# Two late weight loads, a later start of ScalarE's mixing and an earlier LayerNorm in a three-block transformer kernel

## The chip, the cores and the metric

The kernel runs on the 8 cores of one Trainium2 chip. Every core runs the same program on its own data: two sequences of 2048 rows with 1024 columns, out of 16. No core talks to another. A time is the device time in microseconds (us) of the slowest core for one execution; lower is better. A core has TensorE (PE, matmuls, with PEld for its weight loads), VectorE (DVE), ScalarE (ACT), GpSimd (POOL) and SyncE (SP), each with its own list of instructions that it works off in order, and 16 DMA engines that all of them share.

## The reference

A feed-forward block (FFN), a linear attention block and the same FFN again, each ahead of a residual sum:

```python
x = x + 0.5 * ffn(layernorm(x), W_r, W_k, W_v, mu_r, mu_k)
x = x + attn(layernorm(x), qkv_w, qkv_b, gate_w, gate_b, ln_g, ln_b)
x = x + 0.5 * ffn(layernorm(x), W_r, W_k, W_v, mu_r, mu_k)

def ffn(x, ...):          # x_prev: x shifted by one row, zeros in front
    xr = mu_r * x + (1 - mu_r) * x_prev
    xk = mu_k * x + (1 - mu_k) * x_prev
    return sigmoid(xr @ W_r.T) * (square(relu(xk @ W_k.T)) @ W_v.T)

def attn(x, ...):
    xn = layernorm(x) * ln_g + ln_b
    q, k, v = split(xn @ qkv_w + qkv_b)
    k = elu(k * sigmoid(xn @ gate_w + gate_b)) + 1;  q = elu(q) + 1
    return (tril(q @ k.T) @ v) / (sum(q * cumsum(k)) + 1e-6)
```

## The kernel before, in words

**Tiles.** A core's 4096 rows are cut into 8 tiles of 512 rows, a tile into 4 blocks of 128. The program passes 24 positions p: 0 to 7 are the first FFN (on x, its result in y1s), 8 to 15 attention (y1s to y2s), 16 to 23 the second FFN (y2s to y). Position 15 is the last tile of the second sequence in attention, position 16 the first tile of the second FFN. `prepared_at(m)` says at which position the LayerNorm of tile m is worked out: one ahead in attention and for positions 1 and 17, two ahead otherwise.

**One tile's way in.** SP loads a block of x into one of three buffers xp (L323; a load waits until the normalize that read the buffer is done). VectorE takes its statistics (`v_stats`, L541, L543), GpSimd makes the reciprocal deviation of it with two small instructions (`pool_rstd`, L390, L393), VectorE writes the normalized block in bf16 to xn (`v_normalize`, L552). Four transposes by DMA, issued by SP (L337), turn xn into xT (columns on the partitions); they wait for `v_carry`, the copy of the last column of the tile before (L581), and each for its block of xn. The semaphore d_xT counts them. The last of the three xp buffers needed, block 2 of the tile after next, is loaded by SP behind these four transposes.

**Mixing.** The k mixes (i = 0 to 7) and r mixes (8 to 15) make xk and xr from xT. ScalarE scales the shifted xT into one of two buffers u32 (`act_mix`, L446; the first waits for d_xT, number m waits until VectorE has done mix m - 2), VectorE adds the rest (`v_mixing`, L588).

**One FFN tile on TensorE.** Three phases of 8 groups of 8 matmuls: K (L215; output k), R (L223), V (L223). The 8 PSUM banks go round: R's group g takes the bank of K's group g, V's that of R's, the next tile's K that of V's. A bank comes free when ScalarE has read K (Relu L461, then Square L464) or R (Tanh L470), and for V when VectorE has read it into prod (L631; L638 adds two of them to the residual block xr). In the first and second FFN the k mixes for the next tile stand between the tanhs on ScalarE, and on VectorE between the statistics and the product phase. In the product phase VectorE does per block two products, two r mixes and one sum.

**Attention.** Phases G and K in turn, Q (all L215), V (L223), QK (L276), then AV and the denominator (L292, L303), on the tiles of the sequence so far. The transposed input is multiplied by ln_g and ln_b first, four chunks on VectorE (L595, v_xa), four on ScalarE (L453, act_xa), in place in xT. ScalarE copies QK's off-diagonal groups out of PSUM (L511). At position 15 it does the first two k mixes for position 16 behind the copy of group j = 4, and two more behind each of the next three; the copies of j = 5 to 11 so stand behind the first mix and its wait for d_xT. AV's groups wait for those copies.

**Weights.** GpSimd loads all weights with a conversion from f32 to bf16, 2048 KB as landed for a whole one. Those of the first FFN lie in RB, those of attention in RA, loaded by halves during positions 0 to 6 (L401) right behind a `pool_rstd`. Those of the second FFN replace attention's in RA (L397), W_k behind ("K", 15, 7), W_r too, W_v behind ("Q", 15, 7).

The kernel as profiled, where the change and the steps of the prediction touch it:

Of the kernel before, what the change touches and what calls it, by code (L numbers as in the profile page):

```python
# [89 lines left out]
def build_program():  # L90
# [118 lines left out]
                if cc == 7:  # L209
                    banks.done(op, ("K", 0, jc))  # L210

    def pe_wx(t, key, w, jc, act):
        ps = banks.take(t, key)
        for cc in range(8):
            op = t.matmul(out=ps[:], lhsT=w[:, cc, jc * 128:(jc + 1) * 128], rhs=act[:, cc, :],  # L215
                          start=(cc == 0), stop=(cc == 7))
        banks.done(op, key)
# [31 lines left out]
    def pe_attn(t, p):  # L249
        a = p - NT  # L250
        ti = a % NTS
        nj = 4 * ti + 4
        xa = xT[:, :, X0:X0 + TT]
        if a == 0:
            t.wait_ge(d_w["w_g"], 32)
            t.wait_ge(d_w["w_k"], 32)
        t.wait_ge(v_xa, 4 * a + 4)
        t.wait_ge(act_xa, 4 * a + 4)
        for jc in range(8):
            pe_wx(t, ("G", p, jc), wa["g"], jc, xa)  # L260
            pe_wx(t, ("K", p, jc), wa["k"], jc, xa)
        if a == 0:
            t.wait_ge(d_w["w_q"], 32)
        for jc in range(8):
            pe_wx(t, ("Q", p, jc), wa["q"], jc, xa)
        if a == 0:
            t.wait_ge(d_w["w_v"], 32)
        for g in range(8):
            pe_xw(t, ("V", p, g), wa["v"], g, xa)
        t.wait_ge(v_kt, 8 * a + 8)  # L270
        t.wait_ge(v_qt, 8 * a + 8)
        for j in itertools.chain(range(4 * ti, nj), range(4 * ti)):
            lo = max(0, j - 4 * ti) * 128
            ps = banks.take(t, ("QK", p, j))
            for cc in range(8):
                op = t.matmul(out=ps[:, lo:TT], lhsT=KT[:, cc, j * 128:(j + 1) * 128],  # L276
                              rhs=qT[:, cc, lo:TT], start=(cc == 0), stop=(cc == 7))
            banks.done(op, ("QK", p, j))
        banks.evacuated(t, ("V", p, 7))
        for b in range(4):  # L280
            pe_av(t, p, ti, b)
            if b == 0:
                pe_den(t, p, ti)
# [120 lines left out]
    def gpsimd_program(g):  # L404
# [12 lines left out]
        for n in range(1, NPOS):  # L417
            pool_rstd(g, n)
            for i in {2: (0,), 3: (1,), 4: (2,), 5: (3, 4), 6: (5,), 7: (6,), 8: (7,)}.get(n, ()):
                load_w_half(g, ("w_g", "w_k", "w_q", "w_v")[i // 2], i % 2)  # L420
            if n == 2 * NT:
                for name, last in (("w_fk", ("K", n - 1, 7)), ("w_fr", ("K", n - 1, 7)),
                                   ("w_fv", ("Q", n - 1, 7))):
                    banks.wait(g, last)
                    load_w(g, name, wf2[name[3:]], d_w2[name])


    def act_first_xt(s, k):
# [27 lines left out]
    def act_ffn(s, p):  # L456
# [9 lines left out]
        for g in range(8):  # L466
            if f % NT:
                banks.evacuated(s, ("V", p - 1, g))
            ps = banks.wait(s, ("R", p, g))
            op = s.activation(out=th[:, g, :], in_=ps[:], func=AF.Tanh, scale=0.5)  # L470
            banks.release(op, ("R", p, g))
            if mixes and prepared_at(n) < p and 2 <= g < 6:
                act_mix(s, n, 2 * (g - 2))
                act_mix(s, n, 2 * (g - 2) + 1)
        if mixes:
            for i in range(8 if prepared_at(n) < p else 0, 16):
                act_mix(s, n, i)
# [120 lines left out]
    def v_ffn(v, p):  # L598
# [12 lines left out]
        if later:  # L611
            v_stats(v, m, 1)
            v_stats(v, m, 2)
        if mixes:
            banks.wait(v, ("K", p, 7))
            for i in range(8):
                v_mixing(v, n, i)
        elif n < NPOS:
            v_affine(v, n)
        if later:  # L620
            for b in range(3):
                v_normalize(v, m, b)
        if mixes:
            banks.wait(v, ("R", p, 7))
        for b in range(4):
# [196 lines left out]
```

## Time and profile before

| what | value |
|---|---|
| time before, median of 3 runs | 1457.55 us (1449.27 to 1589.32) |
| time of the profiled execution | 1451.7 us |
| its span, slowest core (core 3) | 1450.2 us |
| spans of the 8 cores | 1441.8 to 1450.2 us |
| TensorE busy | 1367.9 us, 94% |
| VectorE busy | 841.2 us, 58% |
| ScalarE busy | 600.3 us, 41% |
| GpSimd busy | 116.8 us, 8% |
| DMA | 196.22 MB, mean 135 GB/s |

The span is the time from the first to the last instruction; the execution's own time is 1.5 us above it. Busy shares are means over stages of different kinds, so what an edit is worth must be read in its own stage: from TensorE's waits, and from what releases them. The rows follow below.

### The profile page before, as it was taken

The page shows a single profiled execution, that of the slowest core. Times are in us where ns is not written, and L with a number is a line of the kernel's source. Part 1 is how long each engine was busy: PE and PEld are TensorE (multiplying, and loading weights), DVE is VectorE, ACT ScalarE, POOL GpSimd, SP SyncE. Part 2 cuts the span into 40 slices and gives each one's busy share as a digit, 9 for nine tenths or more (in the row PEclk, how much of TensorE's full clock was granted, in tenths as well). Part 3 has the DMA queues.
Part 4 walks back from the last instruction along what each step waited for, and adds up shares of the span by engine and source line. Part 5 has one row for each costly group of instructions (what it writes and reads, how often), then busy time and mean ns, then how long its engine had stood idle before and what let it go on. Part 6 is the DMA issues. An engine that isn't in the chain of part 4 may idle for free.

```text
span 1450.2 us, 20748 instructions; the slowest of 8 cores (1441.8 to 1450.2 us)
## 1 busy us (share of the span) xinstructions
PE 1367.9 (94%) x6608; PEld 624.1 (43%) x6608; DVE 841.2 (58%) x1406; ACT 600.3 (41%) x980; POOL 116.8 (8%) x215
## 2 busy tenths in 40 slices
PE   4859999899999999999999999999959999999998
PEld 2323444344444444444444444444424444444443
DVE  6375567655567655627227674724615677766652
ACT  3354545455523432324114232422324466665552
POOL 2100111011001010101001010100100011100000
PEclk9979999999999999999999999999989999999999
DMA  8856685676833333330230515122582666656531
GB/s 160 171 162 185 167 224 159 206 189 175 216 133 88 117 88 116 88 115 29 60 117 30 175 59 146 32 71 102 104 158 98 180 187 200 180 173 204 155 121 74
DMA packets 141322, 196.22 MB, mean 135 GB/s; under 512 B 102432, under 2 KB 102432, under 8 KB 139552
## 3 DMA queue, kind: packets, MB, share of 16 engines
q1 hardware_dynamic: 138624, 173.66, 39.5%
q0 software_dynamic: 2592, 21.23, 8.7%
q8 instruction: 55, 0.90, 0.3%
q14 instruction: 51, 0.42, 0.1%
HBM read 141.65 MB, written 50.33 MB: 132 GB/s over the span
## 4 chain that ended last, share of the span: by engine, by line
PE 70%; SPq 8%; DVE 8%; DMA 7%; issue 4%; ACT 2%; DVEq 0%; POOL 0%; ACTq 0%; POOLq 0%
PE ps L215 31%; PE ps L223 25%; SPq L337 8%; PE ps L292 8%; PE ps L276 6%; DMA xp<-x 4%; DVE xr L638 2%; DVE RC L588 2%; DVE RB L631 2%; DVE bst L541 1%; ACT RC L446 1%; DMA RB<-w_fk 1%; DMA xT<-xn 1%; ACT RC L470 1%; DVE xn L552 1%
## 5 line engine op out<-in xcount | busy, mean ns | idle before, releaser
L215 PE MATMUL ps<-xT,RA 128*128 128x512 bf16 x1536 | 332.8, 379 | 2.5 <-ACT xT L453 2.5
L446 ACT ACTIVATE RC<-xT,cder 128x512 f32<-128x512 bf16 x256 | 177.2, 721 | 259.9 <-DVE RC L588 150.4
L588 DVE SCALAR_TENSOR_TENSOR RC<-xT,cols_s,RC 128x512 bf16<-128x512 bf16 x256 | 185.5, 748 | 82.7 <-ACT RC L446 82.7
L215 PEld LDWEIGHTS ps<-xT,RA 128*128 128x128 bf16 x1536 | 150.1, 98 | 184.2 <-issue 3.4
L541 DVE BATCH_NORM_STATS2 bst<-xp 128x6 f32<-128x512 f32 x186 | 119.2, 683 | 151.4 <-DMA xp<-x 97.9
L491 ACT ACTIVATE RC<-ps,cder 128x512 f32<-128x512 f32 x64 | 44.2, 690 | 222.3 <-PE ps L215 222.2
L292 PE MATMUL ps<-RB,RC 128*128 128x512 bf16 x544 | 121.3, 382 | 15.6 <-ACT RC L511 15.6
L390 POOL TENSOR_SCALAR vare<-mv 128x1 f32<-128x1 f32 x96 | 35.1, 366 | 1235.7 <-DVE mv L543 1235.4
L223 PE MATMUL ps<-RB 128*128 128x512 bf16 x512 | 116.5, 387 | 14.3 <-ACT RC L470 14.2
L215 PE MATMUL ps<-RC,RB 128*128 128x512 bf16 x448 | 102.0, 384 | 19.8 <-DVE RB L631 19.4
L276 PE MATMUL ps<-RC,RB 128*128 128x512 bf16 (+3 forms) x640 | 119.0, 347 | 0.0
L223 PE MATMUL ps<-RB,RC 128*128 128x512 bf16 x512 | 114.4, 385 | 4.2 <-DMA RB<-w_fr 4.2
L631 DVE SCALAR_TENSOR_TENSOR RB<-RC,ps 128x512 f32<-128x512 f32 x128 | 87.5, 684 | 46.2 <-PE ps L223 33.9
L223 PE MATMUL ps<-RA,RB 128*128 128x512 bf16 x512 | 111.8, 379 | 0.0
L223 PE MATMUL ps<-RA,RC 128*128 128x512 bf16 x512 | 111.8, 379 | 0.0
L223 PE MATMUL ps<-RA,xT 128*128 128x512 bf16 x512 | 111.8, 379 | 0.0
L215 PE MATMUL ps<-RC,RA 128*128 128x512 bf16 x512 | 111.8, 379 | 0.0
L470 ACT ACTIVATE RC<-ps 128x512 f32<-128x512 f32 x128 | 73.3, 591 | 48.9 <-PE ps L223 48.9
L511 ACT CAST RC<-ps 128x512 bf16<-128x512 f32 x48 | 27.8, 586 | 150.7 <-PE ps L276 150.7
L461 ACT ACTIVATE RB<-ps 128x512 f32<-128x512 f32 x128 | 75.2, 587 | 33.9 <-PE ps L215 29.7
L292 PEld LDWEIGHTS ps<-RB,RC 128*128 128x128 bf16 x544 | 52.7, 98 | 78.8 <-issue 18.6
L464 ACT ACTIVATE RB<-RB 128x512 bf16<-128x512 f32 x128 | 80.8, 632 | 11.7
(62 smaller groups left out, 1178.2 us busy)
## 6 DMA issues: line engine op xcount, KB each, us to landing
xr<-x SPq DMA_DIRECT2D x32, 512.0 KB, 5.8
y1s<-xr SPq DMA_DIRECT2D x32, 512.0 KB, 3.2
xp<-y1s SPq DMA_DIRECT2D x32, 512.0 KB, 3.7
xr<-y1s SPq DMA_DIRECT2D x32, 512.0 KB, 4.9
y2s<-xr SPq DMA_DIRECT2D x32, 512.0 KB, 2.9
xp<-y2s SPq DMA_DIRECT2D x32, 512.0 KB, 4.3
xr<-y2s SPq DMA_DIRECT2D x32, 512.0 KB, 5.3
y<-xr SPq DMA_DIRECT2D x32, 512.0 KB, 2.9
```

Of the source, the lines that this page charges most:

```text
L215: op = t.matmul(out=ps[:], lhsT=w[:, cc, jc * 128:(jc + 1) * 128], rhs=act[:, cc, :], start=(cc == 0), stop=(cc == 7))
L223: op = t.matmul(out=ps[:], lhsT=act[:, cc, b * 128:(b + 1) * 128], rhs=w[:, cc, h * 512:(h + 1) * 512], start=(cc == 0), stop=(cc == 7))
L276: op = t.matmul(out=ps[:, lo:TT], lhsT=KT[:, cc, j * 128:(j + 1) * 128], rhs=qT[:, cc, lo:TT], start=(cc == 0), stop=(cc == 7))
L292: op = t.matmul(out=ps[h][:], lhsT=aT[:, j, b * 128:(b + 1) * 128], rhs=Vb[:, j, h * 512:(h + 1) * 512], start=(j == 4 * ti), stop=(j == l ...
L337: sy.dma_start(out=xT[:, :, X0 + b * 128:X0 + (b + 1) * 128], in_=xn[:, b, :], transpose=True).then_inc(d_xT, 16)
L446: s.activation(out=u32[:, m % 2, :], in_=xT[:, cc, X0 - 1:X0 - 1 + TT], func=AF.Identity, scale=om[:, cc:cc + 1]).then_inc(act_u, 1)
L461: op = s.activation(out=rl32[:, jc % 2, :], in_=ps[:], func=AF.Relu)
L464: s.activation(out=kaT[:, jc, :], in_=rl32[:, jc % 2, :], func=AF.Square, scale=0.5).then_inc(act_ka, 1)
L470: op = s.activation(out=th[:, g, :], in_=ps[:], func=AF.Tanh, scale=0.5)
L541: op = v.bn_stats(out=bst[:, b, h, :], in_=x[:, h * 512:(h + 1) * 512])
L588: v.scalar_tensor_tensor(out=dst[:, cc, :], in0=xT[:, cc, X0:X0 + TT], scalar=mu[:, cc:cc + 1], in1=u32[:, m % 2, :], op0=ALU.mult, op1=AL ...
L631: op = v.scalar_tensor_tensor(out=prod[:, h, :], in0=th[:, g, :], scalar=1.0, in1=ps[:], op0=ALU.add, op1=ALU.mult)
```

## The change

`load_w_half` and the loads of the first FFN stay. The loads of W_r and W_v for the second FFN wait for d_xT of 64 times 16, that is for the four transposes of tile 16, in place of groups of attention. ScalarE's eight k mixes for the next tile move from behind tanhs 2, 3, 4, 5 to behind tanhs 4, 5, 6, 7. VectorE's normalize of three blocks moves from behind the eight k mixes to ahead of them. In every attention tile the first G group waits only for VectorE's four chunks, and for ScalarE's in its middle.

```diff
--- before.py
+++ after.py
@@ -209,9 +209,11 @@
                 if cc == 7:
                     banks.done(op, ("K", 0, jc))
 
-    def pe_wx(t, key, w, jc, act):
+    def pe_wx(t, key, w, jc, act, act_half=0):
         ps = banks.take(t, key)
         for cc in range(8):
+            if act_half and cc == 4:
+                t.wait_ge(act_xa, act_half)
             op = t.matmul(out=ps[:], lhsT=w[:, cc, jc * 128:(jc + 1) * 128], rhs=act[:, cc, :],
                           start=(cc == 0), stop=(cc == 7))
         banks.done(op, key)
@@ -255,9 +257,8 @@
             t.wait_ge(d_w["w_g"], 32)
             t.wait_ge(d_w["w_k"], 32)
         t.wait_ge(v_xa, 4 * a + 4)
-        t.wait_ge(act_xa, 4 * a + 4)
         for jc in range(8):
-            pe_wx(t, ("G", p, jc), wa["g"], jc, xa)
+            pe_wx(t, ("G", p, jc), wa["g"], jc, xa, 0 if jc else 4 * a + 4)
             pe_wx(t, ("K", p, jc), wa["k"], jc, xa)
         if a == 0:
             t.wait_ge(d_w["w_q"], 32)
@@ -419,10 +420,11 @@
             for i in {2: (0,), 3: (1,), 4: (2,), 5: (3, 4), 6: (5,), 7: (6,), 8: (7,)}.get(n, ()):
                 load_w_half(g, ("w_g", "w_k", "w_q", "w_v")[i // 2], i % 2)
             if n == 2 * NT:
-                for name, last in (("w_fk", ("K", n - 1, 7)), ("w_fr", ("K", n - 1, 7)),
-                                   ("w_fv", ("Q", n - 1, 7))):
-                    banks.wait(g, last)
-                    load_w(g, name, wf2[name[3:]], d_w2[name])
+                banks.wait(g, ("K", n - 1, 7))
+                load_w(g, "w_fk", wf2["k"], d_w2["w_fk"])
+                g.wait_ge(d_xT, 64 * n)
+                load_w(g, "w_fr", wf2["r"], d_w2["w_fr"])
+                load_w(g, "w_fv", wf2["v"], d_w2["w_fv"])
 
 
     def act_first_xt(s, k):
@@ -469,9 +471,9 @@
             ps = banks.wait(s, ("R", p, g))
             op = s.activation(out=th[:, g, :], in_=ps[:], func=AF.Tanh, scale=0.5)
             banks.release(op, ("R", p, g))
-            if mixes and prepared_at(n) < p and 2 <= g < 6:
-                act_mix(s, n, 2 * (g - 2))
-                act_mix(s, n, 2 * (g - 2) + 1)
+            if mixes and prepared_at(n) < p and g >= 4:
+                act_mix(s, n, 2 * (g - 4))
+                act_mix(s, n, 2 * (g - 4) + 1)
         if mixes:
             for i in range(8 if prepared_at(n) < p else 0, 16):
                 act_mix(s, n, i)
@@ -611,15 +613,15 @@
         if later:
             v_stats(v, m, 1)
             v_stats(v, m, 2)
+        if later:
+            for b in range(3):
+                v_normalize(v, m, b)
         if mixes:
             banks.wait(v, ("K", p, 7))
             for i in range(8):
                 v_mixing(v, n, i)
         elif n < NPOS:
             v_affine(v, n)
-        if later:
-            for b in range(3):
-                v_normalize(v, m, b)
         if mixes:
             banks.wait(v, ("R", p, 7))
         for b in range(4):
```

Three places in the instruction lists of the engines. The first is ScalarE at position 1 of the first FFN, from the last Relu and Square on; the L470 rows are the tanhs of R, the L446 rows the k mixes for position 2. Before:

```order
L464 ACTIVATE RB<-RB 128x512 [waits bank3_free]
L470 ACTIVATE RC<-ps 128x512 [waits bank4_free,bank4_full]
L470 ACTIVATE RC<-ps 128x512 [waits bank5_free,bank5_full]
L470 ACTIVATE RC<-ps 128x512 [waits bank6_free,bank6_full]
L446 ACTIVATE RC<-xT,cder 128x512 [waits d_xT,v_mix]
L446 ACTIVATE RC<-xT,cder 128x512 [waits v_mix]
L470 ACTIVATE RC<-ps 128x512 [waits bank7_free,bank7_full]
L446 ACTIVATE RC<-xT,cder 128x512 [waits v_mix] x2
L470 ACTIVATE RC<-ps 128x512 [waits bank0_free,bank0_full]
L446 ACTIVATE RC<-xT,cder 128x512 [waits v_mix] x2
L470 ACTIVATE RC<-ps 128x512 [waits bank1_free,bank1_full]
L446 ACTIVATE RC<-xT,cder 128x512 [waits v_mix] x2
L470 ACTIVATE RC<-ps 128x512 [waits bank2_free,bank2_full]
```

And with the change (L472 is the tanh, L448 the mix):

```order
L466 ACTIVATE RB<-RB 128x512 [waits bank3_free]
L472 ACTIVATE RC<-ps 128x512 [waits bank4_free,bank4_full]
L472 ACTIVATE RC<-ps 128x512 [waits bank5_free,bank5_full]
L472 ACTIVATE RC<-ps 128x512 [waits bank6_free,bank6_full]
L472 ACTIVATE RC<-ps 128x512 [waits bank7_free,bank7_full]
L472 ACTIVATE RC<-ps 128x512 [waits bank0_free,bank0_full]
L448 ACTIVATE RC<-xT,cder 128x512 [waits d_xT,v_mix]
L448 ACTIVATE RC<-xT,cder 128x512 [waits v_mix]
L472 ACTIVATE RC<-ps 128x512 [waits bank1_free,bank1_full]
L448 ACTIVATE RC<-xT,cder 128x512 [waits v_mix] x2
L472 ACTIVATE RC<-ps 128x512 [waits bank2_free,bank2_full]
L448 ACTIVATE RC<-xT,cder 128x512 [waits v_mix] x2
L472 ACTIVATE RC<-ps 128x512 [waits bank3_free,bank3_full]
```

The mix that waits for d_xT now has five tanhs ahead of it, and three pairs of mixes still stand ahead of the last three tanhs.

The second place is VectorE at the same position, from the statistics of the third block to the first product (L631 before, L633 with the change). L588 and L590 are the mixes, L552 and L554 the normalizes. Before:

```order
L541 BN_STATS bst<-xp 128x6 [waits d_xp2]
L541 BN_STATS bst<-xp 128x6
L543 BN_AGGR mv<-bst 128x2 [waits v_step]
L588 SCALAR_TENSOR_TENSOR RC<-xT,cols_s,RC 128x512 [waits bank3_full,act_u]
L588 SCALAR_TENSOR_TENSOR RC<-xT,cols_s,RC 128x512 [waits act_u] x7
L552 TENSOR_SCALAR xn<-xp,mv,rstd 128x1024 [waits d_xT,g_rstd]
L552 TENSOR_SCALAR xn<-xp,mv,rstd 128x1024 [waits g_rstd] x2
L631 SCALAR_TENSOR_TENSOR RB<-RC,ps 128x512 [waits bank3_full,bank4_free,bank4_full]
```

With the change:

```order
L543 BN_STATS bst<-xp 128x6 [waits d_xp2]
L543 BN_STATS bst<-xp 128x6
L545 BN_AGGR mv<-bst 128x2 [waits v_step]
L554 TENSOR_SCALAR xn<-xp,mv,rstd 128x1024 [waits d_xT,g_rstd]
L554 TENSOR_SCALAR xn<-xp,mv,rstd 128x1024 [waits g_rstd] x2
L590 SCALAR_TENSOR_TENSOR RC<-xT,cols_s,RC 128x512 [waits bank3_full,act_u]
L590 SCALAR_TENSOR_TENSOR RC<-xT,cols_s,RC 128x512 [waits act_u] x7
L633 SCALAR_TENSOR_TENSOR RB<-RC,ps 128x512 [waits bank3_full,bank4_free,bank4_full]
```

The three normalizes, and with them the wait for GpSimd's g_rstd of the block whose statistics were just taken, now stand between those statistics and the first mix.

The third place is GpSimd ahead of the second FFN: the last block of tile 16, the three weight loads and the first block of tile 17. Before:

```order
L390 TENSOR_SCALAR vare<-mv 128x1 [waits v_stat]
L393 TENSOR_TENSOR rstd<-vare,mhalf 128x1 [waits g_var]
L397 DMA RA<-w_fk 128x8192 [waits bank2_full]
L397 DMA RA<-w_fr 128x8192 [waits bank2_full]
L397 DMA RA<-w_fv 128x8192 [waits bank2_full]
L390 TENSOR_SCALAR vare<-mv 128x1 [waits v_stat]
L393 TENSOR_TENSOR rstd<-vare,mhalf 128x1 [waits g_var]
```

With the change:

```order
L391 TENSOR_SCALAR vare<-mv 128x1 [waits v_stat]
L394 TENSOR_TENSOR rstd<-vare,mhalf 128x1 [waits g_var]
L398 DMA RA<-w_fk 128x8192 [waits bank2_full]
L398 DMA RA<-w_fr 128x8192 [waits d_xT]
L398 DMA RA<-w_fv 128x8192
L391 TENSOR_SCALAR vare<-mv 128x1 [waits v_stat]
L394 TENSOR_TENSOR rstd<-vare,mhalf 128x1 [waits g_var]
```

Behind the wait for d_xT now stand W_r, W_v and the reciprocal deviations of tile 17.

## Rows read from the trace of the kernel before

**Rows 1.** Waits of TensorE: line, releaser, us in total, times, longest

```profile
PE ps L215 <- DVE RB L631: 19.4, 11, 15.6
...
PE ps L292 <- ACT RC L511: 15.6, 1, 15.6
PE ps L223 <- ACT RC L470: 14.2, 7, 3.7
...
PE ps L215 <- ACT xT L453: 2.5, 2, 1.3
```

**Rows 2.** Timeline, position 15: start, length, engine, instruction, count, [idle before]

```profile
1043.35 25.23 PE L276 MATMUL ps<-RC,RB 128*128 128x512 bf16 x128
...
1048.42 31.68 SPq L337 DMA_TRANSPOSE xT<-xn  x4
...
1082.11 1.34 ACT L446 ACTIVATE RC<-xT,cder 128x512 f32<-128x512 bf16 x2 [24.93 <-DMA xT<-xn]
...
1084.16 7.12 PE L292 MATMUL ps<-RB,RC 128*128 128x512 bf16 x26 [15.58 <-ACT RC L511]
```

**Rows 3.** DMA issues, 1025 to 1175: KB each, median us from issue to landing

```profile
RA<-w_fk POOLq DMA_DIRECT2D x1, 2048.0 KB, 18.9
RA<-w_fr POOLq DMA_DIRECT2D x1, 2048.0 KB, 32.6
RA<-w_fv POOLq DMA_DIRECT2D x1, 2048.0 KB, 42.6
```

**Rows 4.** Timeline of GpSimd: the issue of the second FFN's W_k

```profile
1033.66 0.60 POOL L397 DMA_DIRECT2D RA<-w_fk  x1
```

**Rows 5.** Timeline of TensorE, position 11: the AV group that answers to the last of Rows 2

```profile
724.66 5.78 PE L292 MATMUL ps<-RB,RC 128*128 128x512 bf16 x26
```

**Rows 6.** Timelines: the four transposes in positions 2, 4 and 17; ScalarE's first mix behind the last

```profile
153.00 11.73 SPq L337 DMA_TRANSPOSE xT<-xn  x4
...
242.84 17.22 SPq L337 DMA_TRANSPOSE xT<-xn  x4
...
1167.43 6.29 SPq L337 DMA_TRANSPOSE xT<-xn  x4
...
1176.63 1.34 ACT L446 ACTIVATE RC<-xT,cder 128x512 f32<-128x512 bf16 x2 [3.35 <-DMA xT<-xn]
```

**Rows 7.** Timeline of VectorE, position 1: statistics, first mixes, normalizes, first product

```profile
124.73 1.29 DVE L541 BATCH_NORM_STATS2 bst<-xp 128x6 f32<-128x512 f32 x2 [14.31 <-DMA xp<-x]
...
126.29 1.41 DVE L588 SCALAR_TENSOR_TENSOR RC<-xT,cols_s,RC 128x512 bf16<-128x512 bf16 x2
...
132.76 2.25 DVE L552 TENSOR_SCALAR xn<-xp,mv,rstd 128x1024 bf16<-128x1024 f32 x3
134.93 0.68 DVE L631 SCALAR_TENSOR_TENSOR RB<-RC,ps 128x512 f32<-128x512 f32 x1
```

**Rows 8.** Timeline of GpSimd, position 1: the reciprocal deviation behind those statistics

```profile
127.23 0.87 POOL L393 TENSOR_TENSOR rstd<-vare,mhalf 128x1 f32<-128x1 f32 x1
```

**Rows 9.** Timeline of TensorE, position 1: V's second half, then K of position 2

```profile
129.15 7.07 PE L223 MATMUL ps<-RB 128*128 128x512 bf16 x32 [2.70 <-ACT RC L470]
136.05 7.31 PE L215 MATMUL ps<-RC,RB 128*128 128x512 bf16 x32
...
147.74 3.61 PE L215 MATMUL ps<-RC,RB 128*128 128x512 bf16 x16 [0.38 <-DVE RB L631]
```

**Rows 10.** Timelines, position 17: VectorE's first product, TensorE's K of position 18

```profile
1188.39 0.68 DVE L631 SCALAR_TENSOR_TENSOR RB<-RC,ps 128x512 f32<-128x512 f32 x1
...
1194.88 13.98 PE L215 MATMUL ps<-RC,RA 128*128 128x512 bf16 x64
```

**Rows 11.** Timeline of VectorE, position 0: its first k mixes

```profile
80.59 1.42 DVE L588 SCALAR_TENSOR_TENSOR RC<-xT,cols_s,RC 128x512 bf16<-128x512 bf16 x2 [4.15 <-ACT RC L446]
```

**Rows 12.** Timeline at the start of position 9: VectorE's four chunks, TensorE's first G

```profile
470.38 1.37 DVE L595 TENSOR_SCALAR xT<-xT,cols_s 128x512 bf16<-128x512 bf16 x4
...
473.37 6.85 PE L215 MATMUL ps<-xT,RA 128*128 128x512 bf16 x31 [1.20 <-ACT xT L453]
```

## The prediction, made before the changed kernel was run

> **What bounds the kernel now.** I began with the page's busy shares: TensorE works through most of the span, so the question is where it stands still. The second view is TensorE's waits [rows 1]. Four entries matter: 19.4 us for VectorE's products (one of them 15.6 us, at position 0), 15.6 us in a single wait of AV for ScalarE's copies, 14.2 us for tanhs in seven waits, 2.5 us in two waits of attention for ScalarE's affine step. The change aims at all four. The third view is the timeline around each, which tells whether a wait is the end of a chain or only the place where a longer chain shows. The first FFN and the large wait turn out to be of different kinds.
>
> **Part 1, W_r and W_v behind the transposes.** QK of position 15 runs from 1043.35 for 25.23 us, to 1068.58. The transposes of tile 16 are issued from 1048.42 and hold SP's queue for 31.68 us; ScalarE's first mix, which waits for them, starts at 1082.11, and with it the copies behind it. So TensorE idles 15.58 us and starts AV at 1084.16 [rows 2]. At that time three weight loads are under way, issued from 1033.66 [rows 4] and landing 18.9, 32.6 and 42.6 us after issue, the last one near 1078 [rows 3]: the transposes end as the loads end. The same work without weight loads beside it takes 6.29 us of SP's queue and is seen by ScalarE 9.2 us after its start (1167.43 to 1176.63); with one or two half loads beside it SP's queue was held 11.73 and 17.22 us [rows 6].
>
> With the change only W_k is in flight, to 1052.6 (1033.66 + 18.9) at the latest. I bound the moment D at which ScalarE can mix: at best 1048.42 + 9.2 = 1057.6; at worst as at position 4, 1048.42 + 17.22 + 2.9 (from the end of the queue's 6.29 us to the mix, rows 6) = 1068.5. I take 1048.42 + 11.73 + 2.9 = 1063, since half a load beside the transposes is nearest to what is left of W_k. What D costs: from the mix at 1082.11 to the end of AV's first 26 matmuls at 1091.28 (1084.16 + 7.12) are 9.2 us. The same group undisturbed takes 5.78 us [rows 5], so without a wait it would end at 1068.58 + 5.78 = 1074.4, if D is at most 1065.2. **Gain 16.9 us** (1091.28 - 1074.36); with D at 1068.5 it is 13.6.
>
> What is late next: W_r can be issued only at D. The two loads landed 13.7 and 10.0 us after one another (differences in rows 3); 18.9 for the first and 13.7 for the second give 1063 + 32.6 = 1096. R of position 16 starts, after the gain, near 1109 (the 26 matmuls end 1074.4, then 34 us of AV and K as before the change), V at 1123. W_r has some 27 us to spare, W_v 27. GpSimd's queued deviations of tile 17 are wanted only when position 16 begins, behind D by over 30 us. The store and the xr load of position 15 now share the DMA engines with W_r and W_v; a late xr block holds back a bank that K of position 16 wants five groups later, and I cost it at nothing.
>
> The Trainium skill, "DMA: Bandwidth & Descriptors", section "Issuing engines are not separate DMA queues", says that DMAs of all issuing engines end up on the same 16 DMA engines and interleave. The 31.68 us against 6.29 us agree. By that rule the deferred loads slow the stores of position 15 just as they had slowed the transposes, which could give some of the gain back; it moves my sum by nothing unless the xr block is over 8 us late.
>
> **Part 2, ScalarE's mixes later, LayerNorm ahead of the k mixes.** Here the wait that disappears is not the bound. At position 1 VectorE stands 14.31 us for the last xp block, takes its statistics at 124.73, mixes from 126.29, normalizes from 132.76 and starts its products at 134.93 [rows 7]. TensorE's V waits 2.70 us for a tanh and ends at 136.05; K of the next tile then follows VectorE's product phase, waiting 0.38 us per pair, and ends 3.45 us (16 matmuls at the 216 ns pace of 3.45/16) behind 147.74, at 151.19 [rows 9]. So K ends at the later of "V's end + 13.8" and "first product + 16.3": 149.9 against 151.2. Making V end sooner only lets K wait longer. The product start decides, and hangs on a loop without TensorE: products 18.1 us (134.93 to the transposes at 153.00), transposes 11.7 us [rows 6], the xp load that SP issues behind them (5 us, an estimate: what the near-45 us of a tile leave), 10.2 us from statistics to products [rows 7]: 45 us, against 41.4 for three phases of 13.8. None of the edits shortens a member of that loop.
>
> The LayerNorm edit even lengthens one. The normalize of the third block needs GpSimd's reciprocal deviation, ready at 128.10 (127.23 + 0.87) [rows 8]; until now mixes filled that time. In the new order two normalizes (0.75 us each, 2.25/3) run behind the statistics, the third waits to 128.2, the mixes start at about 128.95 and the products 6.5 us later at 135.4, 0.5 us later than now. The least is nothing, if the two instructions of GpSimd finish under the two normalizes. The bound above is 0.9: GpSimd's second instruction waits for both normalizes, at 127.8, then 0.6 and 0.75 us more. Six tiles (positions 1 to 6): **+3 us**, 0 to 5.
>
> The Trainium skill, "SBUF — State Buffer", section "Who interferes with whom", says that a `tensor_scalar` of VectorE in a two-port mode and a GpSimd instruction exclude each other for an instruction's whole length. The 0.87 us of GpSimd's instruction beside VectorE's mixes shows some blocking already. By the rule the sum would hold 5 us in place of 3.
>
> At position 0 the edit helps: VectorE waits 4.15 us for ScalarE's first mix [rows 11]. The statistics are done by then; the three normalizes start when the transposes land, just before ScalarE's mix, and only 2.25 - 0.8 us of them reach beyond 80.59, so the products come **0.7 us** earlier (2.17 saved behind the mixes, 1.5 added ahead).
>
> In the second FFN the products start at 1188.39 and K at 1194.88; products may start up to 2.5 us before K (16.3 - 13.8), so there are 4 us of slack [rows 10] against at most 0.9. Later tanhs cost nothing: the last is done some 6 us before V wants it. **No change.**
>
> **Part 3, act_half.** At position 9 TensorE idles 1.20 us to 473.37; VectorE's chunks are done at 471.75 (470.38 + 1.37), before TensorE is free at 472.17 [rows 12]. Four matmuls of 0.216 us now fill 0.86 of it. Twice (positions 9 and 13): **1.7 us**.
>
> **Sum.** 1451.7 - 16.9 + 3.0 - 0.7 - 1.7 = 1435.4 us. The profiled execution lies 5.9 us under the median shown, 1457.55, and 2.4 over the fastest, 1449.27.
>
> **Rivals.** (a) *The tanh waits are real time.* If the products' start were set by ScalarE after all, all seven waits of 14.2 us vanish along with the 3 us of cost: 1435.4 - 17.2 = 1418. For it: the waits are listed as TensorE's own, and the edit is made for them. Against: the 0.38 us waits for products in K, right behind. 13%.
>
> (b) *The transposes stay slow.* Their queue is slowed by W_k and the xp loads as much as by the rest; D at 1074, half way: the gain of part 1 falls by 8.8 us, 1444. For it: the transposes of position 4, without a full load beside them, took 17.22 us. Against: W_k lands by 1052.6. 9%.
>
> (c) *The LayerNorm wait takes over, slower than before.* The third normalize waits for GpSimd, the k mixes stand behind it, ScalarE's next mixes behind those, and the last tanhs behind ScalarE. With a price e per tile it decides from (16.9 + 0.7 + 1.7)/6 = 3.2 us; at 4 us, if both GpSimd instructions are shut out by all of VectorE's neighbours in turn, the time is 1432.4 + 24 = 1456. Against: the deviation comes 1.8 us after the statistics now. 4%.
>
> (d) *The change does not do what it says:* W_r and W_v land too late, and V of position 16 waits. They would have to take over 59 us from D, against 42.6 for three loads. 2%, near 1440 to 1450.
>
> **Numbers.** The forecast holds 72%; its own range is 1431 to 1440, from the bounds of part 1 and part 2. I predict 1435. To leave out no more than 2 in 10 the range reaches to (b) and nearly to (a): 1420 to 1446. A measurement of this kernel can tell about 2% (29 us) from no change. Faster by over 2% would be under 1423 by the profile: (a) and a little of the forecast's rest, 14%. Slower by over 2%: 2%. Within: 84%.
>
> **What would show it.** In the changed trace the transposes of tile 16 should hold SP's queue for 6 to 17 us, TensorE's wait for the copies (L511 there, L513 now) be gone, and the two weights land by 1100. The tanh waits in the first FFN should shrink and the waits of K for products grow by about as much, with the tiles still 44 to 46 us apart. The 2.5 us of attention's waits should fall to about 0.8. I am wrong if the first FFN's tiles get closer together than 43 us, if they drift apart by over 2 us, or if TensorE meets a wait for W_r or W_v.

## The result and the profile after

The changed kernel takes 1436.83 us (median of 10 runs, 1434.55 at the lowest) against 1450.72 us for the kernel before on the same chip (10 runs). The ratio is 0.9905, with a 95% interval of 0.989 to 0.992: 13.8 us faster, 11.6 to 16 by the interval. One run of the changed kernel and two of the kernel before took over 100 us longer because some of the cores were slowed, and the ratios in this text leave such runs out. The forecast was 1435 us, and 16.3 us below the profiled execution. The span of the slowest core went from 1450.2 to 1435.2 us.

The cores differ by some us, so I cut each core's span at three starts of TensorE: the first matmul of R at position 1, the first of attention, the first of position 16. Means over the 8 cores of one profiled execution each, worked out from their timelines, in us:

| kernel | to R of position 1 | to attention | attention | second FFN | whole span | slowest core |
|---|---|---|---|---|---|---|
| before | 102.8 | 301.3 | 704.6 | 338.0 | 1446.7 | 1450.2 |
| changed | 101.7 | 304.9 | 686.3 | 337.9 | 1430.8 | 1435.2 |
| difference | -1.1 | +3.6 | -18.3 | -0.1 | -15.9 | -15.0 |

Attention gains, the first FFN loses, as forecast. One execution of a kernel differs from another: the kernel with the weight loads alone, below, has the FFN code of the kernel before and needs 101.8 and 300.6 us for the first two stretches. Differences of 1 or 2 us in this table are no more than that.

TensorE's waits in the changed kernel (line, releaser, us in total, times, longest) answer to [rows 1]:

```profile
PE ps L217 <- DVE RB L633: 24.8, 19, 16.1
...
PE ps L225 <- ACT RC L472: 13.4, 7, 4.4
...
PE ps L217 <- DVE xT L597: 1.3, 1, 1.3
PE ps L217 <- ACT xT L455: 0.7, 2, 0.4
```

The wait of 15.6 us for ScalarE's copies has gone. On these slowest cores waits for tanhs hardly shrank in sum, and those for VectorE's products grew from 11 times, 19.4 us, to 19 times, 24.8 us. As means over the 8 cores, from 100 to 420 us, the tanhs go from 13.5 to 11.6 us and the products from 3.4 to 10.2: the first sign that the edits in the FFN tile moved waits and removed none. The two waits of attention, 2.5 us before, have become three of 2.0 us.

Position 15 on the timeline (start, length, engine, instruction, count, idle before), beside [rows 2]:

```profile
1045.63 25.23 PE L277 MATMUL ps<-RC,RB 128*128 128x512 bf16 x128
...
1050.70 5.98 SPq L338 DMA_TRANSPOSE xT<-xn  x4
...
1061.00 1.33 ACT L448 ACTIVATE RC<-xT,cder 128x512 f32<-128x512 bf16 x2 [1.56 <-DMA xT<-xn]
1061.40 0.53 POOL L398 DMA_DIRECT2D RA<-w_fr  x1 [25.06 <-DMA xT<-xn]
...
1070.69 5.78 PE L293 MATMUL ps<-RB,RC 128*128 128x512 bf16 x26
```

The four transposes hold SP's queue for 5.98 us in place of 31.68, ScalarE mixes from 1061.00, and AV starts right behind QK (1045.63 + 25.23 = 1070.86) with no idle time. The DMA issues from 1010 to 1160 (KB each, us from issue to landing), beside [rows 3]:

```profile
RA<-w_fk POOLq DMA_DIRECT2D x1, 2048.0 KB, 16.6
RA<-w_fr POOLq DMA_DIRECT2D x1, 2048.0 KB, 16.8
RA<-w_fv POOLq DMA_DIRECT2D x1, 2048.0 KB, 27.7
```

W_r lands at 1078 and W_v at 1090, where R and V of position 16 begin at 1111 and 1125.

VectorE at position 1, beside [rows 7]:

```profile
123.18 1.29 DVE L543 BATCH_NORM_STATS2 bst<-xp 128x6 f32<-128x512 f32 x2 [16.25 <-DMA xp<-x]
...
124.75 1.54 DVE L554 TENSOR_SCALAR xn<-xp,mv,rstd 128x1024 bf16<-128x1024 f32 x2
126.80 0.81 DVE L554 TENSOR_SCALAR xn<-xp,mv,rstd 128x1024 bf16<-128x1024 f32 x1 [0.51 <-POOL rstd L394]
127.53 1.41 DVE L590 SCALAR_TENSOR_TENSOR RC<-xT,cols_s,RC 128x512 bf16<-128x512 bf16 x2
...
133.98 0.68 DVE L633 SCALAR_TENSOR_TENSOR RB<-RC,ps 128x512 f32<-128x512 f32 x1
```

From statistics to the first product are 10.80 us, before 10.20. The third normalize stands 0.51 us for GpSimd. GpSimd's two instructions there, beside [rows 8]:

```profile
124.94 0.66 POOL L391 TENSOR_SCALAR vare<-mv 128x1 f32<-128x1 f32 x1 [16.97 <-DVE mv L545]
125.76 0.93 POOL L394 TENSOR_TENSOR rstd<-vare,mhalf 128x1 f32<-128x1 f32 x1
```

And TensorE at positions 1 and 2, beside [rows 9]:

```profile
130.38 6.50 PE L225 MATMUL ps<-RB 128*128 128x512 bf16 x16 [3.12 <-ACT RC L472]
136.71 13.98 PE L217 MATMUL ps<-RC,RB 128*128 128x512 bf16 x64
...
176.51 3.61 PE L225 MATMUL ps<-RB 128*128 128x512 bf16 x16 [1.65 <-ACT RC L472]
180.94 3.61 PE L217 MATMUL ps<-RC,RB 128*128 128x512 bf16 x16 [0.82 <-DVE RB L633]
```

V now waits once, ahead of its last two groups of eight, for the tanh that stands behind the mixes. Behind the wait of 3.12 us the 16 matmuls take 6.50 us, behind the one of 1.65 us only 3.61. Busy times in two stretches around the first wait show why (length, busy us of each engine, then the granted clock PEclk):

```profile
116.00:127.00 11.00, 11.00 (x53) 4.90 (x50) 3.20 (x6) 1.82 (x3) 1.60 (x2) 1.00 0.78 225
127.00:137.00 10.00, 6.88 (x20) 2.47 (x19) 9.11 (x14) 7.24 (x12) 0.00 (x0) 0.66 0.44 157
```

Around the standstill of 3.12 us the granted clock was 0.66 of full speed, as a mean over the second stretch: TensorE had part of it at 1.2 GHz in place of 2.4. The length of a wait alone does not tell this cost: in [rows 9] 2.70 us of waiting were followed by 32 matmuls in 7.07 us, which is full pace.

### The profile page after: what moved, and what is told of

It is laid out like the page before. It is cut to its first block, busy times and chain, and to the rows that moved or that the text cites. A ratio compares the mean times of both kernels' runs of the same rounds, so it can differ in the third digit from the quotient of the medians.

```text
span 1435.2 us, 20747 instructions; the slowest of 8 cores (1427.0 to 1435.2 us)
## 1 busy us (share of the span) xinstructions
PE 1365.9 (95%) x6608; PEld 623.5 (43%) x6608; DVE 841.8 (59%) x1406; ACT 603.1 (42%) x980; POOL 119.2 (8%) x215
## 4 chain that ended last, share of the span: by engine, by line
PE 72%; DVE 7%; DMA 7%; SPq 6%; issue 4%; ACT 2%; POOL 1%; DVEq 0%; ACTq 0%; POOLq 0%
PE ps L217 31%; PE ps L225 25%; PE ps L277 8%; PE ps L293 8%; SPq L338 6%; DMA xp<-x 4%; DVE xr L640 2%; DVE RC L590 2%; DVE bst L543 1%; DVE RB L633 1%; ACT RC L448 1%; DMA RB<-w_fk 1%; DMA xT<-xn 1%; DMA xr<-x 1%; POOL rstd L394 0%
## 5 line engine op out<-in xcount | busy, mean ns | idle before, releaser
L448 ACT ACTIVATE RC<-xT,cder 128x512 f32<-128x512 bf16 x256 | 177.3, 719 | 221.1 <-DVE RC L590 154.3
L217 PEld LDWEIGHTS ps<-xT,RA 128*128 128x128 bf16 x1536 | 149.9, 98 | 184.1 <-issue 3.8
L590 DVE SCALAR_TENSOR_TENSOR RC<-xT,cols_s,RC 128x512 bf16<-128x512 bf16 x256 | 185.6, 748 | 49.1 <-ACT RC L448 49.1
L225 PE MATMUL ps<-RB 128*128 128x512 bf16 x512 | 117.5, 390 | 14.0 <-ACT RC L472 13.4
L217 PE MATMUL ps<-RC,RB 128*128 128x512 bf16 x448 | 102.7, 386 | 24.8 <-DVE RB L633 24.8
L293 PE MATMUL ps<-RB,RC 128*128 128x512 bf16 x544 | 120.0, 379 | 0.0
L225 PE MATMUL ps<-RB,RC 128*128 128x512 bf16 x512 | 111.8, 379 | 3.1 <-DMA RB<-w_fr 3.1
L633 DVE SCALAR_TENSOR_TENSOR RB<-RC,ps 128x512 f32<-128x512 f32 x128 | 87.6, 684 | 42.2 <-PE ps L225 29.9
L472 ACT ACTIVATE RC<-ps 128x512 f32<-128x512 f32 x128 | 74.2, 592 | 70.0 <-PE ps L225 70.0
L466 ACT ACTIVATE RB<-RB 128x512 bf16<-128x512 f32 x128 | 80.6, 630 | 11.7
L277 PEld LDWEIGHTS ps<-RC,RB 128*128 128x128 bf16 x640 | 60.0, 98 | 58.3
```

The lines of the kernel that those rows point to most:

```text
L225: op = t.matmul(out=ps[:], lhsT=act[:, cc, b * 128:(b + 1) * 128], rhs=w[:, cc, h * 512:(h + 1) * 512], start=(cc == 0), stop=(cc == 7))
L293: op = t.matmul(out=ps[h][:], lhsT=aT[:, j, b * 128:(b + 1) * 128], rhs=Vb[:, j, h * 512:(h + 1) * 512], start=(j == 4 * ti), stop=(j == l ...
L448: s.activation(out=u32[:, m % 2, :], in_=xT[:, cc, X0 - 1:X0 - 1 + TT], func=AF.Identity, scale=om[:, cc:cc + 1]).then_inc(act_u, 1)
L466: s.activation(out=kaT[:, jc, :], in_=rl32[:, jc % 2, :], func=AF.Square, scale=0.5).then_inc(act_ka, 1)
L590: v.scalar_tensor_tensor(out=dst[:, cc, :], in0=xT[:, cc, X0:X0 + TT], scalar=mu[:, cc:cc + 1], in1=u32[:, m % 2, :], op0=ALU.mult, op1=AL ...
L633: op = v.scalar_tensor_tensor(out=prod[:, h, :], in0=th[:, g, :], scalar=1.0, in1=ps[:], op0=ALU.add, op1=ALU.mult)
```

## The experiments

Ratios are against the kernel before on the same chip, with their 95% intervals. "Tiles" is the time of six tiles together, from R of position 1 to R of position 7, as the mean over 8 cores: 273.6 us before, 277.2 in the changed kernel.

**One part alone: the weight loads.**

```diff
 banks.wait(g, ("K", n - 1, 7)); load W_k
-W_r behind ("K", n - 1, 7), W_v behind ("Q", n - 1, 7)
+g.wait_ge(d_xT, 64 * n); load W_r; load W_v
```

> The kernel before with one edit: W_r and W_v of the second FFN wait for the transposes of tile 16. Theory (the gain of the change is this edit, the LayerNorm edit gives back about half a microsecond a tile): 16 to 17 us under the kernel before, so a little faster than the full change, by 1 to 3 us. Rival (the edits in the FFN tiles earn part of the gain): 10 us or less under before, slower than the full change.

Measured: 1436.2 us, ratio 0.9906 (0.9892 to 0.992). That is 13.6 us by the ratio (11.6 to 15.7). The rival, 10 us or less, is out. The theory missed twice: 16 to 17 us were expected, and this kernel was to be 1 to 3 us faster than the whole change, while it takes the same time. Attention went from 704.6 to 687.8 us, as the theory had it. The profiled execution, the slowest of four, had one new wait on its slowest core, at the start of attention, of a kind that no core of the kernel before or of the changed kernel has in its profile:

```profile
PE ps L215 <- ACT xT L454: 7.7, 3, 5.0
```

Two of the three waits are the known ones of 1.3 us; the third, 4.99 us, lies at 409.7 on core 4 alone and gives it a span of 1437.3 where the other seven have 1423 to 1430. What made it is open, and it can't be the reason for the whole miss: in the other three executions the slowest core has 1432 to 1435 us. Over all executions that the ratio uses the mean span fell by 15.9 us (1443.9 to 1428.1) and the slowest core's by 14.2. The profiled execution of the kernel before, from which the forecast starts, has a mean span of 1446.7 us, above each of the ten here.

**One part alone: the LayerNorm order.**

```diff
+if later: v_normalize(v, m, 0), 1, 2
 if mixes: eight k mixes
-if later: v_normalize(v, m, 0), 1, 2
```

> The kernel before with one edit: the three normalizes stand ahead of the k mixes on VectorE, ScalarE unchanged. Theory: the products start 0.5 us later per tile in positions 1 to 6 and 0.7 us earlier at position 0, so 2 to 4 us slower than before. Rival (the order is free or helps, since VectorE has idle time): no slower than before.

Measured: 1459.8 us, ratio 1.0057 (1.0043 to 1.0071): 8.3 us slower, where the theory gave 2 to 4. Tiles 280.3 us, 6.7 more than before. The products started as late as in the changed kernel (10.79 us behind the statistics), but with ScalarE's mixes still behind tanh 2, the tanh of group 4, behind two more pairs of mixes, came much later, and TensorE stood longer (position 1, core 4):

```profile
130.98 8.91 PE L223 MATMUL ps<-RB 128*128 128x512 bf16 x31 [5.71 <-ACT RC L470]
139.73 12.46 PE L215 MATMUL ps<-RC,RB 128*128 128x512 bf16 x56
```

```profile
131.00:140.00 9.00, 8.95 (x33) 3.66 (x35) 7.93 (x12) 6.41 (x11) 0.00 (x0) 0.79 0.11 43
```

After 5.71 us of idle time the granted clock over the rest of V was 0.79 in the mean. V ends at 139.73, and "V's end + 13.8" is 153.5 against 134.58 + 16.3 = 150.9 for "first product + 16.3". So here V's end does bound the tile. It does so everywhere: K of positions 2 to 7 waits for a product in none of the 48 cases (six tiles on 8 cores), where it did in 35 of 48 in the kernel before. The rival, that the order is free, is out. The theory had the later products right and the bound wrong: with this edit alone a tile is as long as TensorE's own work and its waits for tanhs.

**One part alone: ScalarE's later mixes.**

```diff
-if mixes and prepared_at(n) < p and 2 <= g < 6:   # mixes 2 * (g - 2), + 1
+if mixes and prepared_at(n) < p and g >= 4:       # mixes 2 * (g - 4), + 1
```

> The kernel before with one edit: ScalarE's k mixes behind tanhs 4 to 7 in place of 2 to 5. Theory (the products' start decides a tile of the first FFN, not the tanhs): within 1 us of before, TensorE's waits for tanh fall and its waits for products rise by as much. Rival (the tanh waits are real time): up to 14 us faster, the tanh waits gone and the others unchanged.

Measured: 1452.54 us, ratio 1.0011 (0.9997 to 1.0026): no change, as the theory had it. TensorE's waits from 100 to 420 us, core 0:

```profile
PE ps L215 <- DVE RB L631: 13.9, 18, 3.0
PE ps L215 <- ACT xT L453: 4.3, 1, 4.3
PE ps L223 <- ACT RC L470: 3.2, 2, 1.6
```

The same stretch on core 3 of the kernel before has 14.2 us for tanhs and 3.8 us for products; as means over the cores, tanhs went from 13.5 to 3.3 us and products from 3.4 to 14.3. Ten us of waits for tanhs became eleven us of waits for products. This is the plainest test of the main argument: most of the waits listed were only where a longer loop showed. Not all of them: K waits for a product in all 48 cases now, so in the 13 of before in which it did not, V's end had been the bound. They are worth little. Tiles are 271.7 us, against 273.6 before and 272.3 with the weight loads alone, where the FFN code is that of before.

**The third normalize put back behind the mixes.** The changed kernel, with

```diff
-v_normalize(v, m, 0), 1, 2; eight k mixes
+v_normalize(v, m, 0), 1; eight k mixes; v_normalize(v, m, 2)
```

> The changed kernel with the third normalize moved back behind the k mixes, the first two ahead of them, so that nothing on VectorE waits for GpSimd's reciprocal deviation there. Theory (the wait for that deviation is the price of the LayerNorm edit): 2.5 to 4 us faster than the change, statistics to products 10.2 us again. Rival (the time is lost by the mixes' own pace or by DMA): as the change.

Measured: 1431.27 us, ratio 0.9872 (0.9856 to 0.9888), by the ratios 4.8 us under the change, a little more than the 2.5 to 4 expected. Tiles 272.5. VectorE at position 1:

```profile
122.44 1.29 DVE L543 BATCH_NORM_STATS2 bst<-xp 128x6 f32<-128x512 f32 x2 [15.78 <-DMA xp<-x]
...
131.92 0.81 DVE L554 TENSOR_SCALAR xn<-xp,mv,rstd 128x1024 bf16<-128x1024 f32 x1
132.64 0.68 DVE L635 SCALAR_TENSOR_TENSOR RB<-RC,ps 128x512 f32<-128x512 f32 x1
```

10.20 us again, and the rival, that the wait for GpSimd plays no part, is out. That wait is the price of the LayerNorm edit, and costs more than half a us per tile in the end: 4.7 us over the six tiles.

**All but the LayerNorm edit.**

```diff
-v_normalize(v, m, 0), 1, 2; eight k mixes
+eight k mixes; v_normalize(v, m, 0), 1, 2
```

> The changed kernel with the normalizes put back behind the k mixes, all other edits kept. Theory (the LayerNorm edit costs its wait for GpSimd, six times about 0.6 us, and gives 0.7 to 1 us at position 0): 2 to 4 us faster than the change, like the kernel with the split LayerNorm (1431.3 us), at most 1 us slower than that. Rival (the two edits in the tile only pay together): as the change or slower.

Measured: 1433.52 us, ratio 0.9884 (0.9864 to 0.9905). By the ratios 3 us under the change, as expected, and 1.7 us above the kernel with the split LayerNorm, where at most 1 was expected; both pairs of intervals overlap, so the times alone don't settle it. Tiles of 272.9 us, against 277.2 and 272.5, point the same way: the edit as made costs, the split doesn't.

**Two normalizes in VectorE's wait for the last block.** The changed kernel, with

```diff
 v_stats(v, m, 1)
+v_normalize(v, m, 0); v_normalize(v, m, 1)
 v_stats(v, m, 2)
-v_normalize(v, m, 0), 1, 2; eight k mixes
+eight k mixes; v_normalize(v, m, 2)
```

> The changed kernel with the first two normalizes ahead of the third block's statistics, in VectorE's wait for that block, and the third behind the k mixes. Theory (a tile of the first FFN is a loop of products, transposes, the last xp load, statistics, mixes and normalizes): the loop loses 2.1 us against the change (10.8 us from statistics to products become 8.7), six times, so some 12 us faster, about 1424. Rival (TensorE or ScalarE bounds the tile): no faster than the split kernel, 1431.

Measured: 1429.86 us, ratio 0.9854 (0.9841 to 0.9868), 7.4 us under the change, not 12. Against the split kernel the intervals of the times overlap, so that it is the tiles that reject the rival: 267.3 us, 5.2 less than the split kernel and 9.9 less than the change, which is 1.65 us a tile of the 2.1 expected. Position 0 gave 1.3 us back (103.0 to R of position 1 against 101.7), where the statistics of the third block now stand behind the transposes. Shortening VectorE's part, from the last xp block to the products, shortens the tile: the loop is the bound.

**Attention's half loads moved away from the transposes.** The changed kernel, with

```diff
-pool_rstd(g, n); half loads {2: (0,), 3: (1,), 4: (2,), 5: (3, 4), 6: (5,), 7: (6,), 8: (7,)}
+pool_rstd(g, n, 0, 3)
+half loads {3: (0,), 4: (1,), 5: (2,), 6: (3, 4), 7: (5,), 8: (6,)}
+pool_rstd(g, n, 3, 4); at n == 8: half load 7
```

> The changed kernel with attention's half weight loads moved by half a position: issued behind the third block's reciprocal deviation, when the transposes have landed, in place of at their start. The last half keeps its place. Theory (the half loads slow the transposes from 6.3 to 11.7 us or more and so bound the loop): transposes take 5 to 8 us, a tile of the first FFN falls from 46 to 42 us, 15 to 22 us faster than the change. Rival (other traffic slows the transposes, or the half loads now slow the xr loads and stores as much): less than 5 us.

Measured: 1408.61 us, ratio 0.9737 (0.9701 to 0.9773). 38 us under the kernel before, 24 under the change by the ratios, a little more than the 15 to 22 expected. On all 8 cores every one of the six tiles took 41.44 us, which is three phases of 13.81; tiles 248.6. The DMA issues from 100 to 400 us, first in the changed kernel, then in this one (KB each and median us to landing; the transposes' line has the landing alone):

```profile
RA<-w_q POOLq DMA_DIRECT2D x2, 1024.0 KB, 12.7
...
xT<-xn SPq DMA_TRANSPOSE x28, 8.5
```

```profile
RA<-w_q POOLq DMA_DIRECT2D x2, 1024.0 KB, 16.3
...
xT<-xn SPq DMA_TRANSPOSE x28, 3.3
```

The same bytes are moved at another time. A transpose lands in 3.3 us in place of 8.5, a half load takes some us longer, which nobody waits for. At position 2 the four transposes hold SP's queue 5.36 us, where they took 11.73 us in [rows 6]:

```profile
182.44 5.36 SPq L338 DMA_TRANSPOSE xT<-xn  x4
```

**Both of the last two.**

```diff
+two normalizes ahead of v_stats(v, m, 2), the third behind the k mixes
+half loads behind the transposes
```

> The changed kernel with both: two normalizes in VectorE's wait and the half loads behind the transposes. Theory: TensorE's three phases of 13.8 us then bound a tile, 41.5 to 42.5 us, and the second of the two adds little: 18 to 25 us faster than the change, about 1414. Rival (the loop stays the bound): both gains add, more than 27 us; or, if the half loads collide with the xr loads, no better than with the normalizes alone.

Measured: 1408.66 us, ratio 0.9706 (0.9692 to 0.9721). By the ratios that is 29 us under the change, above the 18 to 25 expected and inside the rival's "more than 27". The tiles decide against the rival: 248.6 us again, the same as without the shorter VectorE part, so TensorE is the bound there and that part adds nothing. By its ratio it is the fastest kernel of this study, 3% under the kernel before; from the half loads alone it can't be told apart, since the intervals overlap.

**The half loads alone, on the kernel before.**

```diff
+half loads behind the transposes, as above; no part of the change
```

> The kernel before with one edit: attention's half weight loads behind the third block's reciprocal deviation, as in the kernel of 1408.6 us; no part of the change. Theory (the half loads beside the transposes are the whole reason for tiles of 45 us in the first FFN): its tiles fall to 41.4 us without the help of the change, the tanh waits vanish with them, about 25 us faster than before; AV's wait of 15.6 us stays. Rival (the later mixes are needed for it): tiles stay over 42 us and some tanh waits remain.

Measured: 1437.59 us, ratio 0.9861 (0.9786 to 0.9937), 20 us by the ratio where 25 were expected, with a wide interval that allows 9 to 31 us. The mean span of the profiled execution is 1425.0, 21.7 less than before. Tiles 250.3, 23.3 less than before: on the cores 4 to 7 all of 41.44 us, on core 0 the first 43.46 and the others 41.44. Its waits on core 2:

```profile
PE ps L215 <- DVE RB L634: 16.2, 1, 16.2
PE ps L292 <- ACT RC L514: 15.4, 1, 15.4
```

No wait for a tanh is left, with ScalarE's mixes where they always were; AV's wait stays. What made the longer tiles that are left is open. So the later mixes and the LayerNorm order were never needed for it.

**W_v of the first FFN held back at position 0.** The kernel with the half loads moved, and

```diff
+g.wait_ge(d_xp[0], 32)
 load_w(g, "w_fv", wf1["v"], d_w["w_fv"])
```

> The kernel of 1408.6 us (half loads behind the transposes) with W_v of the first FFN held back at position 0 until the xp block 2 of tile 1 has landed. Theory (at position 0 the weight loads crowd out the xp blocks, as they crowd out transposes later): the xp block lands some 8 us earlier, W_v still comes near V's start, and TensorE's 16 us wait at position 0 falls to 6 to 12 us; 4 to 9 us faster. Rival (the DMA engines are full there, what xp gains W_v loses): V of position 0 waits by as much, no change.

Measured: 1417.51 us, ratio 0.9739 (0.9645 to 0.9833). That is no change against 0.9737, but the interval is too wide to exclude the 4 to 9 us. The stage tells more: R of position 1 starts at 101.9 us, as the mean of the cores, and at 101.8 without the edit. The waits of its slowest core:

```profile
PE ps L217 <- DVE RB L637: 8.3, 1, 8.3
PE ps L225 <- DMA RB<-w_fv: 4.8, 1, 4.8
```

The wait at position 0 is halved, from 16.3 to 8.3 us. The wait for W_v takes 4.8 us of that back, and V behind it takes 16.09 us, where it took 13.97 in the changed kernel. The mean span is 1404.4 against 1402.8. The rival holds: while the first weights come in, what xp gains W_v loses.

## Why the prediction was right, point by point, and where it was off

- **Part 1, the wait of AV.** Forecast 16.9 us. Attention got 18.3 us shorter, of which the weight loads alone gave 16.8 (704.6 to 687.8). The mechanism is as told: transposes, ScalarE's first mix, copies, AV. The moment D was mis-sized: I took 11.73 us of SP's queue from a tile with half a weight load beside it, and it was 5.98; the mix came 10.3 us behind the first transpose, not 14.6. It cost nothing, as any D up to the threshold gives the same gain. What "is late next" was right: W_r and W_v landed 33 and 35 us before R and V of position 16 (1111 and 1125). The y2s store of that stretch took 4.8 us to land, before 2.9; nobody waited for it.
- **Part 2, no gain from the tanhs.** Right, and shown by the single edit (1.0011). "The product start decides" was read from position 1 and does not hold in 13 of the 48 cases of the kernel before: at position 2 of core 3 V's last 32 matmuls take 8.75 us behind a wait of 2.43 us, and K follows with no wait. The sign I gave was off in the changed kernel: the waits for tanhs shrank by 1.9 us in the mean of the cores (on the slowest, 13.4 us against 14.2), and those of K for products grew by 6.8 (3.8 to 8.8 us). The LayerNorm edit starts the mixes later, and tanhs 6 and 7 stand behind them on ScalarE; my own chain under rival (c) said so, my list of signs did not. The other sign, tiles 44 to 46 us apart, left out the tile in which two half loads stand beside the transposes: it takes 50.7 us, and 50.6 before. The loop gives that too, 45 us and 17.22 - 11.73 of longer transposes.
- **The price of the LayerNorm edit.** Forecast 3 us, 0 to 5. The start of the products moved by 0.60 us at position 1, forecast 0.5, and the third normalize waited as worked out. The stage lost 3.6 us. Taking the edit out gives back 4.3 us of tiles and 3 us of time, splitting it 4.7 us of tiles and 4.8 us of time. By the tiles the term was too small by a third or so, still inside its bounds. Its upper bound does not come out of its own terms: 127.8 + 0.6 + 0.75 us and 6.5 us of mixes are 135.65, which is 0.7 us behind 134.93 and not 0.9. GpSimd's two instructions end at 125.60 and 126.69, each just behind a normalize (the two end at about 125.52 and at 126.29), and take 0.66 and 0.93 us; beside VectorE's statistics (at 1025.44 of the same trace) they take 0.19 and 0.55 us. The Trainium skill, "SBUF — State Buffer", section "Who interferes with whom", has a two-port `tensor_scalar` and a GpSimd instruction exclude each other for an instruction's whole length, and these ends agree with it. The 5 us that the prediction estimated by that rule rest on the 0.9 us, and are 4 us with 0.7.
- **What the step left out.** The sum treated the two edits in the tile apart. Alone, the LayerNorm edit costs 8.3 us of time and 6.7 us of tiles; with the later mixes, 3 to 5 of either. So the later mixes are worth nothing that these runs can tell by themselves, and some 2 to 5 us beside the LayerNorm edit. As the two traces read, V's wait then falls on a later group and is shorter (3.12 against 5.71 us at position 1). Waits for tanhs are 11.6 us in the mean of the cores, against 23.2 with the LayerNorm edit alone. By the prediction's own figures V's end had 1.3 us of room at position 1 (149.9 against 151.2); a wait of 5.71 us and the clock used it up.
- **Position 0.** Forecast 0.7 us. The table has 1.1, which one pair of executions can't tell: the start of R of position 1 lies between 98 and 107 us, by core. Over five kernels without the edit (the kernel before among them) it is 102.5 us in the mean, over four with it 101.8, so the forecast fits.
- **The second FFN.** Forecast nothing, measured 0.1.
- **act_half.** Forecast 1.7 us, 1.5 in the mean of the cores (687.8 to 686.3), but not as forecast. The waits were to fall from 2.5 to about 0.8 us. They are 0.4 to 0.6 us on four cores, and on the other four 1.8 to 2.0 us, since VectorE's chunks come late there for one position. The timeline of such a core at position 9, beside [rows 12]:

```profile
476.01 1.02 PE L217 MATMUL ps<-xT,RA 128*128 128x512 bf16 x4 [1.31 <-DVE xT L597]
477.43 2.75 PE L217 MATMUL ps<-xT,RA 128*128 128x512 bf16 x12 [0.40 <-ACT xT L455]
```

  Four matmuls now stand between two waits, and the first is as long as the one before the change.
- **The sum.** 16.3 us forecast; 13.8 by the ratio (11.6 to 16.0). The two profiled executions have 15.9 in the mean span and 15.0 in the slowest core's, but that of the kernel before was a long one: 1446.7 us of mean span, against 1443.9 in the ten executions that the ratio of the weight loads alone uses. By stages I find 16.8 + 1.5 + 0.8 us of gain and 4.3 of cost, so 14.8; the LayerNorm term, 1.3 us over its forecast, explains about half of the 2.5 us that the forecast had too much, and the rest is open.
- **The loop itself** was the step that most of the forecast for the FFN rested on, and three experiments confirm it: shortening VectorE's part shortens the tile (1.65 us), shortening the transposes brings it to TensorE's bound (41.44 us), shortening the tanh path does next to nothing. The LayerNorm edit alone shows its limit: V's end was near enough to take over. The Trainium skill, "DMA: Bandwidth & Descriptors", section "Issuing engines are not separate DMA queues", says that DMAs run on the same 16 engines and interleave, whichever engine issued them; the 8.5 us against 3.3 us of a transpose for the same bytes agree. What I did not see when I wrote the prediction is that the change cured this collision at one place, position 15, and left it at six others, where it was worth more.

## What to carry to other kernels

When an engine's listed waits are short and many, ask what loop decides the period before curing them: here 14 us of waits for tanhs became waits for products and no time. A bulk load that nobody needs soon should be issued behind the small transfers that somebody needs now, and everywhere, not only where the largest wait is: the same idea at the half loads was worth 24 us. And before moving work ahead in an engine's order, look at what its operands wait for; three normalizes moved ahead brought a wait for another engine into the loop, two did not.

## What the runs showed of the hardware

- Transposes by DMA came in much later beside weight loads under way: four of them held SP's queue for 5.4 to 6.3 us alone, 11.7 to 17.2 us beside loads of 1024 KB, 31.7 us beside three of 2048 KB. A load of 2048 KB that landed 1.6 us after their start (1035.74 + 16.6 against 1050.70) left them at 5.98 us.
- Standing still can cost TensorE more than the wait: after 1.65 us of waiting 16 matmuls took 3.61 us, after 3.12 us they took 6.50. The length of the wait does not settle it. Behind 2.43 us (kernel before, core 3, at 174.50) 32 matmuls took 8.75 us, behind 2.70 us [rows 9] 7.07, and behind 3.76 us (the LayerNorm order alone, core 4, at 221.96) 31 matmuls took 6.85, at full pace.
- The gain of the slowest of 8 cores and that of the mean span differ by 1 or 2 us either way. For the weight loads alone the mean span fell by 15.9 us and the slowest core's by 14.2; for the kernel with the split LayerNorm it was 17.8 and 19.1.
